# Routing by a table of ranks: rows stored by token and gathered by the networks, in place of rows scattered to slots

### What does this kernel compute?

```python
x = _layernorm(x + attention(x))                      # 16 heads, bucketed bias
logits = x_flat @ Wr.T
topk_scores, topk_experts = top_k(softmax(logits), 2)  # normalised to sum 1
cap = int(1.25 * (T * 2 / 8))                          # 2560
for e in range(8):
    match = topk_experts == e
    elig = match.any(-1) & ~fallback
    pos = jnp.cumsum(elig) - 1                         # place among e's tokens, in token order
    kept, overflow = elig & (pos < cap), elig & (pos >= cap)
    y_flat = y_flat.at[idx].add(ffn_e(x_flat[idx]) * w[:, None])   # idx: the kept tokens
    y_flat = where(overflow, ffn_fallback(x_flat), y_flat)
    fallback = fallback | overflow
return _layernorm(x + y_flat)
```

### What does the change do?

Rows are no longer scattered. Each part of `merge` (now four of 16 tiles) stores its rows in token order, by one ordinary DMA. For each network and tile of tokens the running rank of every token is kept; at the end this table (585 entries of 128 ranks, and the number of its first token) is capped, transposed on TensorE and stored to `rank_d`, and the last rank of every entry is spread over all partitions (`upto`). In `ffn` each slot finds its entry by a compare with all 585 ends and a sum, fetches that entry's ranks by an indirect DMA, finds its token by a compare with 128 ranks and a sum, and fetches the token's row by a second indirect DMA. The 112 filler stores are gone.

```diff
 NTILE = NFULL + NHALF
 EVERY = NFULL // NHALF
-FILL = 1
 CHUNK, CHUNKS = 4, 4
+TILES = TT + 1
+ENTRIES = NETS * TILES
+ROW5 = ENTRIES // 5
+assert ROW5 * 5 == ENTRIES and ROW5 <= P
...
     c["c_first"] = np.broadcast_to(np.arange(NETS, dtype=np.float32) * CAP, (P, NETS))
     c["c_step"] = np.broadcast_to(np.array([CAP] * NE + [T], np.float32), (P, NETS))
     fill = np.zeros((P, 2, XW), np.float32)
+    fill[:, :, E] = NE
     fill[:, :, XW - 1] = T + np.arange(2)[None, :] * P + np.arange(P)[:, None]
     c["c_fill"] = fill.reshape(P, 2 * XW)
+    last = np.zeros((P, P), np.float32)
+    last[P - 1] = 1
+    c["c_last"] = last
+    ends = np.zeros((NETS, TILES), np.float32)
+    ends[:, TT] = np.array([CAP * (e + 1) for e in range(NE)] + [SPARE])
+    c["c_ends"] = np.broadcast_to(ends.reshape(ENTRIES), (P, ENTRIES))
+    start = np.arange(TILES, dtype=np.float32) * P
+    start[TT] = T + RT
+    c["c_start"] = np.broadcast_to(start, (NETS, TILES)).reshape(5, ROW5).T[:, :, None]
+    none = np.zeros((1, P + 1), np.float32)
+    none[0, P] = T + RT
+    c["c_none"] = none
     c["c_before"] = (np.arange(P)[:, None] < np.arange(P)[None, :]).astype(np.float32)
     return c
...
-    xg_d = dram("xg_d", [ROWS, XW], F32)
+    xg_d = dram("xg_d", [T + RT, XW], F32)
+    rank_d = dram("rank_d", [ENTRIES + 1, P + 1], F32)
     acc_d = dram("acc_d", [T + RT, E], F32)
...
-        row_i = keep("row_i", [P, NTILE], I32)
-        merge(nc, a, ot_d, xg_d, acc_d, filled, ident, net_f, net_i, row_i, first_loads, otl, xr, merge_in)
-        ffn(nc, a, xg_d, acc_d, ident, net_f, net_i, row_i)
+        row_f = keep("row_f", [P, NTILE])
+        token = keep("token", [P, TT])
+        upto = keep("upto", [P, ENTRIES])
+        merge(nc, a, ot_d, xg_d, acc_d, rank_d, filled, ident, net_f, net_i, row_f, token, upto, first_loads, otl, xr, merge_in)
+        ffn(nc, a, xg_d, acc_d, rank_d, ident, net_f, net_i, row_f, token, upto)
...
-            sp.dma_start(xg_d[SPARE:ROWS, :].rearrange("(p k) e -> p (k e)", k=2), fill[:]).then_inc(filled, 16)
+            sp.dma_start(xg_d[T:T + RT, :].rearrange("(p k) e -> p (k e)", k=2), fill[:]).then_inc(filled, 16)
...
-                if x % 9 == 4 and x // 9 < SPARE // RT // FILL:
-                    sp.wait_ge(scores_done, x)
-                    row = x // 9 * (FILL * RT)
-                    sp.dma_start(xg_d[row:row + FILL * RT, :].rearrange("(n p k) e -> p n (k e)", p=P, k=2),
-                                 fill[:].rearrange("p (o e) -> p o e", o=1).to_broadcast([P, FILL, 2 * XW])).then_inc(filled, 16)
...
-PARTS = (15, 14, 13, 11, 11)
+PARTS = (16, 16, 16, 16)
 assert sum(PARTS) == TT and TT % 4 == 0
...
+        rank = sb("rank", [P, NETS, TILES])
+        rank_t = sb("rank_t", [P, 5, P + 1])
+        last = sb("last", [P, P])
+        ends = sb("ends", [P, ENTRIES])
...
+            def store_rows(q):
+                t0, t1 = begin(q), ENDS[q]
+                sp.wait_ge(slots_done, q + 1)
+                sp.dma_start(xg_d[t0 * P:t1 * P, :].rearrange("(t p) e -> p t e", p=P), x1s[:, t0:t1, :]).then_inc(rows_stored, 16)
+
+            sp.dma_start(rank_d[ENTRIES:ENTRIES + 1, :], a["c_none"]).then_inc(rank_stored, 16)
+            q = 0
             for c in range(NB, NCH):
+                while (c - NB + 1) * TC > ENDS[q] + NETS + 7:
+                    store_rows(q)
+                    q += 1
                 sp.wait_ge(y_done, (c - NB + 1) * TC)
                 sp.wait_ge(added, (c - NB + 1) * TC)
                 load_chunk(sp, c)
+            for p in range(q, len(PARTS)):
+                store_rows(p)
+            sp.wait_ge(rank_copied, 2)
+            sp.dma_start(rank_d[0:ENTRIES, :].rearrange("(m r) e -> r m e", r=ROW5), rank_t[0:ROW5]).then_inc(rank_stored, 16)
+            sp.wait_ge(rank_stored, 32)
+            sp.wait_ge(rows_stored, 16 * len(PARTS))
+            sp.wait_ge(filled, 32)
 
         @block.gpsimd
         def _(pool):
             pool.memset(eps[:], EPS).then_inc(eps_set, 1)
-            last_row = pool.to_reg(ROWS - 1)
-            pool.wait_ge(filled, 16 * (2 + SPARE // RT // FILL))
-            for t in range(TT):
-                if t == begin(part_of(t)):
-                    pool.wait_ge(slots_done, part_of(t) + 1)
-                if t >= NS:
-                    pool.wait_ge(scattered[t % NS], (t // NS) * 32)
-                for c in range(TOPK):
-                    pool.indirect_dma_start(xg_d, bass.IndirectOffsetOnAxis(slot_s[:, t, c:c + 1], 0), x1s[:, t, :], None,
-                                            bounds_check=last_row, oob_is_err=False).then_inc(scattered[t % NS], 16)
-            for k in range(NS):
-                pool.wait_ge(scattered[k], 32 * (TT // NS))
 
...
+            flat = rank[:].rearrange("p e t -> p (e t)")
+            pe.wait_ge(capped_rank, 1)
+            for m in range(5):
+                mm = pe.transpose(px[0:ROW5, m // 4, m % 4 * P:m % 4 * P + P], flat[:, m * ROW5:(m + 1) * ROW5], ident[:])
+            mm.then_inc(rank_turned, 1)
+            pe.matmul(py[:, 0, :], last[:], flat[:, 0:512], start=True, stop=True)
+            pe.matmul(py[:, 1, 0:ENTRIES - 512], last[:], flat[:, 512:], start=True, stop=True).then_inc(spread, 1)
 
         @block.scalar
         def _(act):
@@ -1114,6 +1140,9 @@
                     if m >= 2:
                         act.wait_ge(routed, m - 1)
                     act.activation(x1t[:, m % 2], px[:, m % 2, 0:E], ACT.Copy).then_inc(turned_out, 1)
+            act.wait_ge(rank_turned, 1)
+            act.activation(rank_t[0:ROW5, 0:4, 0:P], px[0:ROW5, 0, :].rearrange("p (m n) -> p m n", n=P), ACT.Copy).then_inc(rank_copied, 1)
+            act.activation(rank_t[0:ROW5, 4, 0:P], px[0:ROW5, 1, 0:P], ACT.Copy).then_inc(rank_copied, 1)
             act.wait_ge(x1_stored, 16 * NCH)
...
                 k = PARTS[q]
                 dve.wait_ge(counted, q * NETS + e + 1)
+                dve.scalar_tensor_tensor(out=rank[:, e, begin(q):ENDS[q]], in0=pp[:, 0:k], scalar=at[:, e:e + 1], in1=elig[:, 0:k], op0=ALU.add, op1=ALU.add)
                 then(dve.scalar_tensor_tensor(out=kept[:, 0:k], in0=pp[:, 0:k], scalar=room[:, e:e + 1], in1=elig[:, 0:k], op0=ALU.is_lt, op1=ALU.mult))
                 then(dve.tensor_tensor(nfb[:, 0:k], rest[:, 0:k], kept[:, 0:k], ALU.add))
-                dve.scalar_tensor_tensor(out=taken[:, 0:k, e], in0=pp[:, 0:k], scalar=at[:, e:e + 1], in1=kept[:, 0:k], op0=ALU.add, op1=ALU.mult)
                 dve.tensor_tensor(count[:, e:e + 1], count[:, e:e + 1], pp[:, k:k + 1], ALU.add)
...
                 dve.wait_ge(counted, (q + 1) * NETS)
-                then(dve.scalar_tensor_tensor(out=fbs[:, 0:k], in0=pp[:, 0:k], scalar=at[:, NE:NETS], in1=f_, op0=ALU.add, op1=ALU.mult))
+                dve.scalar_tensor_tensor(out=rank[:, NE, t0:t1], in0=pp[:, 0:k], scalar=at[:, NE:NETS], in1=f_, op0=ALU.add, op1=ALU.add)
                 dve.tensor_tensor(count[:, NE:NETS], count[:, NE:NETS], pp[:, k:k + 1], ALU.add)
-                for c, oh in enumerate((oh1, oh2)):
-                    then(dve.tensor_tensor(tmp[:, 0:k], oh[:, 0:k], taken[:, 0:k], ALU.mult))
-                    then(dve.tensor_reduce(s_, tmp[:, 0:k], AX.X, ALU.add))
-                    then(dve.tensor_tensor(s_, s_, n_, ALU.mult))
-                    if c == 0:
-                        dve.tensor_tensor(slot_s[:, t0:t1, c], s_, fbs[:, 0:k], ALU.add)
-                    else:
-                        dve.scalar_tensor_tensor(out=slot_s[:, t0:t1, c], in0=f_, scalar=float(ROWS), in1=s_, op0=ALU.mult, op1=ALU.add)
                 then(dve.tensor_tensor(s1[:, 0:k], m1[:, 0:k], m2[:, 0:k], ALU.add))
...
+            dve.wait_ge(step, chain[0])
+            dve.tensor_tensor(rank[:, 0:NE], rank[:, 0:NE], first[:, 1:].rearrange("p (e o) -> p e o", o=1).to_broadcast([P, NE, TILES]),
+                              ALU.min).then_inc(capped_rank, 1)
             tile_list()
-
-
-def ffn(nc, a, xg_d, acc_d, ident, net_f, net_i, row_i):
+            dve.wait_ge(spread, 1)
+            dve.tensor_tensor(upto_all[:, 0:512], py[:, 0, :], ends[:, 0:512], ALU.add)
+            then(dve.tensor_tensor(upto_all[:, 512:], py[:, 1, 0:ENTRIES - 512], ends[:, 512:], ALU.add))
+
+
+def ffn(nc, a, xg_d, acc_d, rank_d, ident, net_f, net_i, row_f, token, upto):
...
+    NL = 2
...
+    def landed(t, n):
+
+        return 16 * sum(blocks(x) for x in range(t % n, t + 1, n))
...
-            def load_rows(t):
-                q, kb = ORDER[t], blocks(t)
-                row = sp.value_load(row_i[0:1, q:q + 1], min_val=0, max_val=SPARE)
-                if t >= NX:
-                    sp.wait_ge(turned, t - NX + 1)
-                    sp.wait_ge(aux_read, t - NX + 1)
-                sp.dma_start(xin[:, t % NX, 0:kb], xg_d[bass.ds(row, kb * P), :].rearrange("(p k) e -> p k e", k=kb)).then_inc(x_in[t % NX], 16)
-
-            load_rows(0)
-            load_rows(1)
             for t in range(NTILE):
```

(133 more changed lines are left out.)

### Where does the old version spend its time?

How to read it: one execution, slowest core, us unless ns; L and a number is a source line. 1 busy time by engine, 2 the same in 40 slices (tenths; PEclk the granted TensorE clock), 3 DMA queues, 4 the chain that set the end, 5 groups by cost and what they waited for, 6 DMA issues and landing times. The chain is left out here.

```text
span 3462.9 us, 58261 instructions
## 1 busy us (share of the span) xinstructions
PE 3133.3 (90%) x18920; PEld 2061.3 (60%) x18920; DVE 2118.4 (61%) x5230; ACT 2061.8 (60%) x4107; POOL 1293.2 (37%) x1772
## 2 busy tenths in 40 slices
PE   7978999999999999999999968562999999999992
PEld 4644555545555555554555537451888888888881
DVE  6868999988998898998999937452111111111116
ACT  4547999989999999998999942010232323232321
POOL 3434444444444444444444411534222222232321
PEclk9988999999999999999999988665999999999996
DMA  7882424333333433334243225413566666666666
GB/s 235 283 281 69 82 65 87 72 94 79 69 80 70 97 73 78 81 67 91 72 87 78 64 81 160 141 68 133 179 207 195 210 200 215 195 211 200 213 191 217
DMA packets 286771, 464.87 MB, mean 134 GB/s; under 512 B 58483, under 2 KB 195317, under 8 KB 267795
## 3 DMA queue, kind: packets, MB, share of 16 engines
q1 hardware_dynamic: 250002, 409.69, 40.8%
q0 software_dynamic: 25728, 34.82, 4.7%
q10 hardware_dynamic: 10752, 16.78, 1.3%
HBM read 316.25 MB, written 144.45 MB: 133 GB/s over the span
## 5 line engine op out<-in xcount | busy, mean ns | idle before, releaser
L824 DVE CUSTOM_DVE_ANT_0 tot<-sc,gbias 128x1024 f32<-128x1024 f32 x1024 | 1240.2, 1211 | 28.4 <-POOL gbias L685 28.2
L685 POOL TENSOR_SCALAR gbias<-slab_a,gs 128x484 f32<-128x484 f32 x1024 | 687.6, 673 | 869.7 <-DVE negm L824 847.0
L878 ACT ACTIVATE probs<-tot,negm 128x640 f32<-128x640 f32 (+2 forms) x1024 | 767.3, 749 | 44.6 <-DVE negm L824 36.7
L1434 ACT ACTIVATE f_hid<-f_ph,f_w_up 128x256 f32<-128x256 f32 (+1 forms) x584 | 268.6, 460 | 678.4 <-PE f_ph L1393 673.4
L727 PE MATMUL sc<-ks,qs 120*128 120x512 bf16 x2048 | 615.5, 381 | 38.4 <-PEq L188 20.7
L836 DVE COPY wt<-pb 128x256 f32<-128x256 f32 (+1 forms) x1024 | 398.1, 389 | 168.4 <-PE pb L748 168.0
L1393 PE MATMUL f_ph<-f_xt,f_w_up 128*128 128x256 f32 (+1 forms) x2336 | 485.8, 366 | 11.6 <-DMA f_w_up<-in_w_up 10.9
L1405 PE MATMUL f_py<-f_w_down,f_hid 128*128 128x256 f32 x2176 | 481.6, 379 | 0.0
L903 ACT ACTIVATE wt<-pa 128x256 f32<-128x256 f32 (+1 forms) x1024 | 447.7, 437 | 42.4 <-PE pa L739 28.9
L739 PEld LDWEIGHTS pa<-ident,probs 128*128 128x128 f32 x2560 | 329.8, 140 | 227.5 <-issue 97.9
L1393 PEld LDWEIGHTS f_ph<-f_xt,f_w_up 128*128 128x128 f32 x2336 | 420.7, 191 | 68.4 <-DMA f_w_up<-in_w_up 14.6
(11 more groups left out here) (186 smaller groups left out, 2967.8 us busy)
## 6 DMA issues: line engine op xcount, KB each, us to landing
f_w_down<-in_w_down SPq DMA_DIRECT2D x73, 1152.0 KB, 5.2
f_w_up<-in_w_up SPq DMA_DIRECT2D x73, 1028.0 KB, 7.7
xg_d<-fill SPq DMA_DIRECT2D x113, 260.0 KB, 2.7
ks<-k_d SPq DMA_DIRECT2D x192, 128.0 KB, 5.0
qs<-q_d SPq DMA_DIRECT2D x384, 64.0 KB
v_d<-vt SPq DMA_DIRECT2D x16, 1024.0 KB, 6.2
vs<-v_d SPq DMA_DIRECT2D x32, 512.0 KB, 6.8
rcb<-rc_d SPq DMA_DIRECT2D x64, 256.0 KB
```

The lines of the kernel that those rows point to most:

```text
L685: pool.tensor_scalar(gbias[x % NG][:, SIDE:SIDE + BAND], slab[:, hh, :], gs[u % 2][:, i, hh:hh + 1], 1.0, ALU.mult, ALU.mult).then_inc(gbi ...
L824: dve.tensor_tensor_reduce(tot[x % 2][:], sc[:, x % 2, :], gbias[x % NG][:, w:w + N], -1.0, 3.0e38, ALU.add, ALU.min, negm[h % 2][:, c:c + ...
L878: act.activation(probs[x % 2][:, 0:hi - lo], tot[x % 2][:, lo:hi], ACT.Exp, bias=negm[h % 2][:, c:c + 1], scale=-1.0).then_inc(near_done, 1)
```

### How fast was the old version?

| what | before |
|---|---|
| time, median of 3 runs | 3460.62 us (3452.88 to 3470.57) |
| the profiled execution's own time | 3464.74 us, its span 3462.9 us |
| busy share of the span | PE 90%, PEld 60%, DVE 61%, ACT 60%, POOL 37% |
| granted TensorE clock, mean | 0.949 of full speed |
| merge's stretch in the trace | up to about 2405 us |
| networks' stretch | about 2408 to 3350 us |

### What happened to the run time?

The edit saved 3.4% of the run time.

The changed kernel takes 3345.82 us (3342.88 to 3346.86, 4 runs) beside 3462.89 us (3452.88 to 3470.57, 4 runs) of the kernel before, run on the same chip: 0.9657 of the time, with an interval of 0.9642 to 0.9671, 117 us less.

The account below looks back on a forecast made before the run. The prediction took merge to be bound by stalls beside the scatters, and the networks by PE. Sum: 3461 - 88 (stalls) - 6 (networks' start) + 10 (stores) + 12 (networks) = 3389 us; predicted 3388, range 3350 to 3430.

Parts of the forecast that it names:

- The stalls beside the scatters are worth 88 us: Merge, second exponential's table load to last place: 43 steps at 3.0 us take 130 us instead of 218.6, removing about 88.
- no scatter fell between the two loads: Merge, first two exponential table loads: 15 tiles apart, 45.3 us without scatters, giving 3.0 us a step including routing.
- The start of the networks is 6 us shorter: Last place to networks' first transpose: tile list, table store, compares and gathers take 30 us instead of 36, saving 6.
- The four large stores give 10 us back: Merge: four row stores of 2 MB each disturb it somewhat, costing 10 us.
- The networks cost 12 us more, since gathers queue behind the adds: Networks: up to four more indirect DMAs a tile at 1.57 us each, little slack in half tiles; 12 us lost.
- The feared way to 3500 us: Networks: late rows make PE wait about 2 us for each of 73 tiles, over 120 us in all; slower 0.05.

### Why was the prediction right in its direction and short by 42 us?

The main cause of the 117 us is that the 128 scatters are gone from merge. With them left out of the old kernel and nothing else changed (its networks then compute on filler rows), it took 3363.16 us instead of 3462, 98.5 us less. Their bytes are not what costs: with 16 bytes a row instead of 1040 the time stayed at 3461.09 us. With each scatter waiting for the one before it, the stretch of merge from the first exponential's table load (ScalarE's, at the start of a part's routing) to the last token's place fell from 264.1 to 187.6 us, beside 180.2 without scatters. In a burst TensorE's results reach ScalarE and VectorE up to 22 us late, all three stand still, and the granted clock is 0.50.

The forecast took 88 us of stalls and 6 us at the networks' start off the time, and set 10 us for the stores and 12 us for the networks against them. What failed is what it set against the gain, and a term that it left out: neither cost was there, the networks even gave 12.4 us back, and the fewer parts were worth 15 us.

- **"The stalls beside the scatters are worth 88 us": the mechanism right, the size right by luck.** The forecast gave the stretch from the second exponential's table load to the last place 130 us, where 218.6 us stood. The old kernel without its scatters took 138.7 us for it, so the scatters cost 80 us there; counted from the first table load they cost 83.9 us. The changed kernel with the old five parts took 129.0 us, but in it VectorE's arithmetic for the slots, which went with the scatters, is shorter as well. The forecast's count had a slip at both ends: by the program's loop the two table loads lie 14 steps apart and not 15, and 44 steps follow and not 43. The pace was then 3.24 us and the stretch 142 us, which is near the 138.7 us measured, and the saving 76 us. That no scatter fell between the two loads was wrong too, by little: the first burst begins at 2147.0 us, 6 us ahead of the second load.
- **"The start of the networks is 6 us shorter": right.** From the last place to the first transpose it went from 35.8 to 30.3 us; tile list, table, two compares and two gathers take almost what the last burst took. In the old kernel without scatters, where neither stands there, it was 13.1 us, so what the change put there costs 17 us.
- **"The four large stores give 10 us back": wrong, there is no sign of it.** With a DMA share of 0.82 in the stretch that holds a store and loads, PE was busy 14.82 of 15 us. The changed kernel with the old parts, which has the stores, was 7.2 us quicker through merge than the old kernel without scatters, which has none. The old kernel's stalls had taught me to fear DMA in merge; the run with 16-byte rows shows that it wasn't the bytes.
- **The parts were left out of the sum: a missed term of 15 us.** Four parts of 16 instead of five save one routing round. I took the plan of parts as unchanged. In the changed kernel the old parts cost 14.9 us (3360.72 beside 3345.82 us). In the old kernel the new parts gave nothing (3464.81 us, 1.0007): the last place came 13.4 us earlier, and ten more scatters stood behind it.
- **"The networks cost 12 us more, since gathers queue behind the adds": wrong in sign, and with 24 us the largest miss.** They took 12.4 us less. GpSimd, which issues the gathers and the scatters that add the results, had the room (gathers at 1.02 to 1.07 us each, where the sum had 1.57), and no rows came late: PE's waits in the networks, behind the first transpose, fell from 11.6 to 1.5 us. 4.5 us of that is at the start. Before, the first weights were asked for behind three loads of rows, 1.1 us after the first transpose began, and the first up-projection came 6.2 us after it. Now they are asked for at 2278.06 us, the search for entries and tokens keeps PE waiting for another 19 us while they land, and the up-projection comes 1.7 us after the transpose. The others are waits for weights of 0.5 to 1.9 us each, 5.8 us in all, spread over the stage. Loading weights ahead of rows in the old kernel left 5.4 us of them. Why they are gone stays open, as do the last 2 us of the stage, which is no more than two executions of the same code differ by.
- **The feared way to 3500 us, rows that come late at most tiles, did not occur.** Two dependent gathers and compares, started three to four tiles ahead, were always done.

In spans: merge is 105.1 us shorter, the start of the networks 5.5 and the networks 12.4, and with 0.6 us less ahead of merge and 1.7 more behind the networks that makes, but for rounding, the 121.8 us between the two profiles. From merge's first table load to its last place the gain is 107.0 us: 83.9 for the scatters, 15.9 for the parts, and 7.2 between the old kernel without scatters and the changed one with the old parts. The shorter slot arithmetic can account for these 7.2 us, but no run tested it alone. Merge's head, ahead of the first table load, was 1.9 us longer.

What stays open in the mechanism: the runs show that TensorE's signals are late when scatters of 128 rows are issued every 1.28 us, and not when they follow one another at 2.8 us. Whether the number outstanding or the rate is what counts was not separated, nor which path fills up. The run with one in flight was a single one, but its 187.6 us lie 76 us from the stretch with bursts, and executions of the same code differ in it by 4.

### What carries over to other kernels?

Where engines with work to do stand idle in the same stretch as a burst of indirect DMAs, price the stretch by its pace without the burst (count the steps in the program's loop), and expect that difference back when the burst goes; don't charge the replacement for bytes unless a row shows bytes to cost something. A gather just before use can be cheaper than a scatter just after production, if its issue spreads over a stage bound by another engine. Count every constant that the diff touches beside its main idea: here the split into parts was worth 15 us after the main change and nothing without it, and the slot arithmetic that went with the scatters may have been worth 7.

### What did the runs show of the hardware?

- GpSimd's indirect scatters issued back to back (1.28 us apart, at most 8 in flight by the program's waits) delay what TensorE tells the other engines. In the kernel before, ScalarE took the transposes 0.04 us after their end 6 us into the first burst; those of 2164.3 and 2170.9 us it took 17.4 and 18.7 us late, and VectorE took a count 21.7 us late. ScalarE's result reached TensorE in 0.06 us in the same stretch.
- It doesn't depend on bytes: with 16 or 1040 bytes a row (2 or 115 GB/s from 2175 to 2190 us) merge took 265.0 and 264.1 us from its first table load to its last place.
- Shorter series did no harm: in the changed kernel's networks four gathers in a row, 1.32 to 1.39 us apart, left ScalarE's activations at their 0.86 us pace.
- One at a time, a scatter of 128 rows of 1040 bytes took 2.8 us from issue to issue, so pacing by landing traded the stalls for a tail of 236.9 us.
